# Sixteen-head attention in four layers: projections dealt over other tokens, queries and keys prepared further ahead, and part of the clearing moved

## What was changed

In the 64-wide attention the norm, the transposes and the modulation of a group are done one group step earlier, so that a step begins with tokens already transposed; the second half of the value projection is moved up, ahead of the wait for the gated output. The loops run one iteration fewer, and two steps are written out behind them. In the 8-wide attentions the tokens are transposed 12 instead of 11 sequences ahead; the projections of a group, dealt 1-2-2 and the output projection over four sequences, are dealt 2-2-1-1; VectorE's work between the sequences is dealt to match; and the keys' parts are written to DRAM between the two halves of the queries' rows. The clearing of the third pair of stacks moves from VectorE in the setup to GpSimd at the start of layer 0. Fewer idle products keep TensorE busy: 2 instead of 4 in the setup, and 5 instead of 6 and 6 instead of 8 ahead of the first scores.

```diff
@@ -218,7 +218,7 @@
                              start=True, stop=True).then_inc(s.mod_mm, 1)
             pe.wait_ge(s.made, 10)
             pe.wait_ge(s.rows_in, 16)
-            keep_running(nc, m, idle_ps[:], 4)
+            keep_running(nc, m, idle_ps[:], 2)
 
         @block.vector
         def _(dve):
@@ -226,8 +226,6 @@
             for p in range(2):
                 nc.vector.memset(m.k_stack[p][:], 0.0)
                 nc.vector.memset(m.top[p][:], 0.0)
-            nc.vector.memset(m.k_stack[2][:], 0.0)
-            nc.vector.memset(m.q_stack[2][:], 1.0)
 
             dve.wait_ge(s.mask_in, 32)
             nc.vector.tensor_scalar(valid[:, 0, :], mask0[:], 0.0, None, ALU.not_equal).then_inc(s.chain, 1)
@@ -338,7 +336,7 @@
     wq, wk, wv, wo = (w[:, D * i:D * (i + 1)] for i in range(4))
     a, b_ = (m.a1, m.b1) if layer else (m.a0, m.b0)
     out_bias = m.rows[:, D * ROWS.index(f"l{layer}_bo"):][:, 0:D]
-    AHEAD = 2 * G + G - 1
+    AHEAD = 3 * G
     with ExitStack() as ctx:
         ph = f"att{layer}"
         sb, ps = alloc(ctx, nc, ph)
@@ -364,7 +362,7 @@
         m_ps = [ps(f"m_ps{i}") for i in range(2)]
         s = sems(ctx, nc, ph, "square", "dev", "guard", "rstd", "shift", "xn", "xt", "ht", "q_mm", "k_mm", "qf", "kf",
                  "split", "split0", "full0", "rotary_in", "q_swap_mm", "k_swap_mm", "q_turn", "k_turn", "full", "q_split", "k_split",
-                 "q_out", "k_out", "stack0", "stack1", "stack2", "v_mm", "v",
+                 "q_out", "k_out", "cleared", "stack0", "stack1", "stack2", "v_mm", "v",
                  "s_mm", "s_free", "top_mm", "top_t", "t_mm", "t_free",
                  "o_mm", "o_sb", "o_turned", "recip", "mixed", "mixed_turned", "ot", "out_mm", "biased", "x", "bn", "stats")
         stack = s.stack0, s.stack1, s.stack2
@@ -382,10 +380,10 @@
                     sp.dma_start(k_stack[u % STACKS][KS * r:KS * r + 1, :, :],
                                  mask.unsqueeze(1).to_broadcast([1, HJ, G * T])).then_inc(stack[u % STACKS], 16)
 
-            def rows(scratch, dst, side, done):
+            def rows(scratch, dst, side, done, halves):
                 src = scratch.rearrange("s (d r j) t -> (s d) r (j t)", d=DH, r=2)
                 to = dst[:].rearrange("r j t -> r (j t)")
-                for r in range(2):
+                for r in halves:
                     row = KS * r + 1
                     for run in RUNS:
                         first, n = run[side], DH * run[2]
@@ -393,6 +391,8 @@
                         row += n
 
             for u in range(STACKS):
+                if u == 2 and layer == 0:
+                    sp.wait_ge(s.cleared, 2)
                 masks(u)
             for u in range(NG):
                 p, c = u % 2, u % STACKS
@@ -408,16 +408,20 @@
                     sp.wait_ge(s.t_mm, 2 * G * (u - STACKS + 1))
                     masks(u)
                 sp.wait_ge(s.q_out, 16 * (u + 1))
-                rows(qs, q_stack[c], 0, stack[c])
+                rows(qs, q_stack[c], 0, stack[c], (0,))
                 if u > 0:
                     sp.wait_ge(s.k_split, u + 1)
                     sp.dma_start(ks.rearrange("s p t -> p s t"), k_parts[:]).then_inc(s.k_out, 16)
+                rows(qs, q_stack[c], 0, stack[c], (1,))
                 sp.wait_ge(s.k_out, 16 * (u + 1))
-                rows(ks, k_stack[c], 1, stack[c])
+                rows(ks, k_stack[c], 1, stack[c], range(2))
 
         @block.gpsimd
         def _(pool):
             done = 0
+            if layer == 0:
+                nc.gpsimd.memset(k_stack[2][:], 0.0).then_inc(s.cleared, 1)
+                nc.gpsimd.memset(q_stack[2][:], 1.0).then_inc(s.cleared, 1)
 
             def split(u, value, parts, at, value_sem, turn, turn_sem, out_sem, done_sem):
                 nonlocal done
@@ -515,7 +519,7 @@
                 modulate(k)
                 if k + G < AHEAD:
                     norm(k + G)
-                if not rotate and k % G == G - 1:
+                if not rotate and k < 2 * G and k % G == G - 1:
                     evacuate(k // G, 0)
                     evacuate(k // G, 1)
             norm(AHEAD)
@@ -526,13 +530,11 @@
                     products(n - 1)
                 if n > 2:
                     by_channel(n - 3)
-                if not rotate and g + 2 < NG and b == 1:
-                    evacuate(g + 2, 0)
                 exps(n, 1)
                 if k < NB:
                     modulate(k)
-                if not rotate and g + 2 < NG and b == 1:
-                    evacuate(g + 2, 1)
+                if not rotate and g + 2 < NG and b < 2:
+                    evacuate(g + 2, b)
                 if k + 1 < NB:
                     norm(k + 1)
             products(NB - 1)
@@ -638,16 +640,20 @@
                 dve.wait_ge(s.bn, (2 * g + 2) * G)
                 nc.vector.tensor_copy(m.stats[:, G * g:G * (g + 1), :], bn[:, :, 0:2]).then_inc(s.stats, 1)
 
+            TURNS = [(0, 0), (1, 1), (1, 0), (2, 1)]
+
             def between(g, b, slot):
 
-                if b == 0 and g > 1:
-                    (stats_out, stats_in)[slot](g - 2)
-                if b in (1, 2) and rotate and g + 2 < NG:
-                    rotated(g + 2, 2 * b - 1 - slot)
-                if b == 3 and slot == 1 and g + 2 < NG:
+                if rotate and g + 2 < NG and (b, slot) in TURNS:
+                    rotated(g + 2, TURNS.index((b, slot)))
+                if (b, slot) == (2, 0) and g + 2 < NG:
                     values(g + 2)
-                if b == 3 and slot == 0 and g > 0:
+                if (b, slot) == (3, 0) and g > 0:
                     residual(g - 1)
+                if (b, slot) == (0, 1) and g > 1:
+                    stats_in(g - 2)
+                if (b, slot) == (3, 1) and g > 1:
+                    stats_out(g - 2)
 
             for u in range(2):
                 if rotate:
@@ -827,7 +833,7 @@
                     project(u, which)
             for k in range(2 * G, AHEAD):
                 transposed(k)
-            keep_running(nc, m, s_ps[:, 0:BANK], 8 if layer else 6)
+            keep_running(nc, m, s_ps[:, 0:BANK], 6 if layer else 5)
             scores(0, 0)
             scores(0, 1)
             turn_tops(0)
@@ -849,16 +855,14 @@
                 if n + 2 < NB:
                     scores(n + 2, 0)
                 scores_by_key(n, 1)
-                if b == 1 and front:
-                    project(g + 2, 1 if rotate else 2)
-                if b == 2 and front:
-                    project(g + 2, 3)
+                if b < 3 and front:
+                    project(g + 2, 2 * b)
                 if b == 3 and g > 0:
                     project_out(g - 1)
                 if n + AHEAD < NB:
                     transposed(n + AHEAD)
-                if b < 3 and front and (rotate or b != 1):
-                    project(g + 2, 2 * b)
+                if b < 2 and front and rotate:
+                    project(g + 2, 2 * b + 1)
             turn_mixed(NB - 3)
             weighted(NB - 1)
             turn_products(NB - 2)
@@ -1649,12 +1653,11 @@
                                          scale=SCALE64).then_inc(t_free[c % 2], 1)
 
             def step(g, p, more):
+                if more:
+                    modulate(g + 1)
                 for b in range(G3):
                     n = g * G3 + b
-                    exps(n, b, (0,))
-                    if more and b == 0:
-                        modulate(g + 1)
-                    exps(n, b, (1,))
+                    exps(n, b, (0, 1))
                     if more:
                         evacuate(g + 1, 1 - p, *((0, NJ) if b == 0 else (NJ, NJ + 2 * G3)))
                     exps(n, b, (2, 3))
@@ -1664,9 +1667,11 @@
             modulate(0)
             evacuate(0, 0, 0, NJ + 2 * G3)
             step(0, 0, True)
-            with act.Fori(0, NG3 // 2 - 1) as i:
+            with act.Fori(0, NG3 // 2 - 2) as i:
                 step(2 * i + 1, 1, True)
                 step(2 * i + 2, 0, True)
+            step(NG3 - 3, 1, True)
+            step(NG3 - 2, 0, True)
             step(NG3 - 1, 1, False)
             prepare(nc, m, ACT.Sqrt)
 
@@ -1722,12 +1727,10 @@
                 dve.wait_ge(s.x, g + 1)
                 token_stats(nc, dve, bn, s.bn, s.stats, m.x, m.stats, g, G3)
 
-            def step(g, more):
+            def step(g, more, front):
                 for b in range(G3):
                     n, first = g * G3 + b, isinstance(g, int) and g == 0
                     follows = b == 0 or more
-                    if more and b == 0:
-                        norm(g + 1)
                     if not first:
                         divide(n - 2, b, 1)
                     if b == 1 or not first:
@@ -1744,6 +1747,8 @@
                         stats(g - 1)
                     if follows:
                         top_by_head(n + 1, 1 - b)
+                    if front and b == 1:
+                        norm(g + 2)
 
```

(36 more changed lines are left out.)

## The program it belongs to

```python
# layer 0: HD = 8, 16 heads
h = layer_norm(x) * g * (1 + scale) + shift          # scale, shift from cond
q, k, v = split_heads(h @ wq + bq), split_heads(h @ wk + bk), split_heads(h @ wv + bv)
q, k = rotary(q), rotary(k)
scores = where(mask, einsum('bhqd,bhkd->bhqk', q, k) / sqrt(HD), -inf)
x = x + merge(softmax(scores) @ v) @ wo + bo
x = x + gelu(norm2(x) @ ff_w1 + ff_b1) @ ff_w2 + ff_b2
# layer 3: DH = 64, 16 heads, no mask
h = layer_norm(x) * (1 + sc_msa) + sh_msa
q, k, v = split_heads(h @ W_qkv)
x = x + g_msa * (merge(softmax(q @ k.T / 8) @ v) @ W_out + b_out)
x = x + g_mlp * (gelu(modulate(layer_norm(x)) @ W1 + b1) @ W2 + b2)
```

## The kernel as it stood

| | |
|---|---|
| median of 3 runs | 1324.66 us (1322.02 to 1327.72) |
| profiled execution | 1321.08 us, span 1319.4 us, mean granted clock 0.969 |
| PE busy | 1142.5 us, 87% |
| PE weight loads busy | 793.5 us, 60% |
| DVE busy | 746.0 us, 57% |
| ACT busy | 668.8 us, 51% |
| POOL busy | 287.3 us, 22% |

### Its profile

The page is one execution under the profiler, slowest core; times in us unless marked ns, Lnnn a source line. Parts: engine busy times, 40 slices in busy tenths (PEclk is TensorE's granted clock), DMA queues, the critical chain, the costliest instruction groups (busy, mean ns, idle before and its releaser), DMA issues. The chain is left out here.

```text
span 1319.4 us, 31973 instructions
## 1 busy us (share of the span) xinstructions
PE 1142.5 (87%) x12058; PEld 793.5 (60%) x12058; DVE 746.0 (57%) x1641; ACT 668.8 (51%) x1209; POOL 287.3 (22%) x314
## 2 busy tenths in 40 slices
PE   4689888798688987899786799999999999998698
PEld 2256666466356665466574466676666666666466
DVE  7368877424257775444697445555555555556422
ACT  1256655554367765333678455544454554553263
POOL 6434442010334520100646100000000000000131
PEclk9789999899789999999999999999999999999899
DMA  6544543000545550000100311111111111111101
GB/s 207 149 109 101 121 105 67 1 1 1 111 108 123 120 124 2 0 1 1 65 1 1 128 34 33 32 38 39 34 32 32 32 35 41 36 32 35 30 25 40
DMA packets 41462, 73.53 MB, mean 56 GB/s; under 512 B 8144, under 2 KB 29072, under 8 KB 37776
## 3 DMA queue, kind: packets, MB, share of 16 engines
q1 hardware_dynamic: 40880, 71.17, 21.8%
q10 hardware_dynamic: 480, 0.96, 0.2%
HBM read 40.59 MB, written 14.73 MB: 42 GB/s over the span
## 5 line engine op out<-in xcount | busy, mean ns | idle before, releaser
L597 DVE TENSOR_REDUCE top<-att_s_ps 128x8 f32<-128x1024 f32 x128 | 156.0, 1219 | 61.0 <-PE att_s_ps L745 60.7
L1790 PE MATMUL att_m_ps<-att_ht,w 128*128 128x256 f32 x512 | 121.0, 390 | 13.3 <-ACT att_ht L1625 13.3
L1648 ACT ACTIVATE att_probs<-att_t_ps 128x512 f32<-128x512 f32 x128 | 71.4, 599 | 83.4 <-PE att_t_ps L1834 83.4
L1790 PEld LDWEIGHTS att_m_ps<-att_ht,w 128*128 128x128 f32 x512 | 89.3, 189 | 36.9 <-ACT att_ht L1625 14.4
L1632 ACT COPY att_qk<-att_m_ps 128x512 f32<-128x512 f32 x128 | 75.1, 586 | 68.5 <-PE att_m_ps L1790 68.5
L1709 DVE RECIPROCAL att_recip<-att_sum_ps 128x512 f32<-128x512 f32 x32 | 107.3, 3352 | 2.5 <-PE att_sum_ps L1858 1.0
L508 ACT ACTIVATE att_probs<-att_t_ps,all_masked_cols 128x1024 f32<-128x1024 f32 x64 | 71.3, 1115 | 71.5 <-PE att_t_ps L774 71.1
L1830 PEld LDWEIGHTS att_t_ps<-att_qk 64*128 64x128 f32 x1024 | 77.8, 187 | 44.9 <-issue 28.3
L506 ACT ACTIVATE att_probs<-att_t_ps,all_masked_cols 128x1024 f32<-128x1024 f32 x64 | 71.3, 1115 | 58.8 <-PE att_t_ps L774 58.7
L1608 POOL TENSOR_TENSOR tokens<-tokens,att_gated_bias 128x256 f32 (+1 forms) x16 | 11.8, 735 | 406.1 <-DVE att_xn L308 406.0
L1830 PE MATMUL att_t_ps<-att_qk 64*128 64x128 f32 x1024 | 95.3, 304 | 0.4 <-DVE att_top_t L1693 0.4
(11 more groups left out here) (252 smaller groups left out, 2319.2 us busy)
## 6 DMA issues: line engine op xcount, KB each, us to landing
att_spread<-att_recip SPq DMA_DIRECT2D x256, 64.0 KB, 2.0
q_scratch<-att_q_parts SPq DMA_DIRECT2D x16, 384.0 KB, 2.5
k_scratch<-att_k_parts SPq DMA_DIRECT2D x16, 384.0 KB, 6.1
q_stack<-q_scratch SPq DMA_DIRECT2D x32, 192.0 KB
k_stack<-k_scratch SPq DMA_DIRECT2D x32, 192.0 KB
q_stack<-q_scratch SPq DMA_DIRECT2D x32, 128.0 KB
k_stack<-k_scratch SPq DMA_DIRECT2D x32, 128.0 KB
gates_l<-gate_scratch SPq DMA_DIRECT2D x1, 4096.0 KB, 11.9
```

Of the source, the lines that this page charges most:

```text
L597: nc.vector.tensor_reduce(top[n % 2][:].rearrange("p (r k) -> p r k", r=2)[:, :, QUAD * half:QUAD * (half + 1)], s_ps[:].rearrange("p (r h ...
L1648: nc.scalar.activation(probs[b][:, BANK * c:BANK * (c + 1)], t_ps[c % 2][:], ACT.Exp, scale=SCALE64).then_inc(t_free[c % 2], 1)
L1790: last = nc.tensor.matmul(m_ps[i % 2][:, C * k:C * (k + 1)], m.w3[:, at:at + 128], ht[:], start=True, stop=True)
```

## On the chip

New time over old: 0.9691, so faster.

The change took the kernel from 1323.34 to 1282.45 us (medians of four runs each), a ratio of 0.9691 (0.9644 to 0.9738). The profiled execution took 1280.17 us, its span 1278.4 us at a mean granted clock of 0.977.

The account below looks back on a forecast made before the run. The prediction took TensorE to set the pace in the 64-wide attention. Savings of 13 (64-wide) + 6 and 5 (8-wide layers 0 and 1) + 4 (setup) = 28 us gave 1297 us, range 1285 to 1311 us.

Parts of the forecast that it names:

- The step that failed: 8-wide attentions: waits for fourth tokens and keys' rows go, part returns as maxima waits; 6 us layer 0, 5 us layer 1.
- The 64-wide layer: 64-wide attention: waits for modulated tokens and gated output go, 0.82 and 0.38 us a group, 0.3 us returns; 13 us.
- The setup: Setup: VectorE loses clearings of 1.76 and 3.47 us; if the tokens have landed, it ends about 4 us earlier.
- The strongest rival: 64-wide groups: late division and maxima cost over 1.2 us each; layers' first scores start at low clock; 1332 us; slower 0.04.

## Looking back

### Why the prediction was right on the side and too small in size

The kernel became 40.9 us faster, 1323.34 to 1282.45 us, where 28 us less and a range of 1285 to 1311 us had been predicted. The side was right; the time fell below the range.

**The main cause.** Of the 41 us by which the two profiled executions differ, 26.2 came in the two 8-wide layers, where TensorE's work hardly changed and its waiting went. In five steady groups of each layer its idle time fell from 11.2 to 2.1 us (layer 0) and from 8.8 to 2.7 us (layer 1), and the groups from 111.0 to 100.6 and from 100.2 to 93.2 us. With the tokens transposed 12 sequences ahead as the only change there, layer 1's five groups took 94.4 us, 5.8 of the 6.9 us; layer 0's took 106.9 us. With only the keys' parts written earlier, layer 0's took 106.4 us and layer 1's 100.2 us. With both, and the clearings moved out of the setup, they took 102.2 and 94.1 us. The rest, 1.5 and 0.9 us, came with the new dealing of the projections and of VectorE's work, which was not run by itself.

**The step that failed: "Part comes back as waits for the maxima ... I count 6 us in layer 0 and 5 us in layer 1."** The prediction had rightly named the waits that would go: 1.0 us for the fourth token of each of six groups, and some for the keys' rows. Its sum for them was too small: the two layers gave 15.2 and 11.1 us, 10.4 and 6.9 us of it in the five steady groups. First, it took several microseconds back with no row for them, and hardly anything came back: in the steady groups TensorE's waits for maxima rose from 0.2 to 1.6 us in layer 0 and from 0.6 to 0.9 us in layer 1. Second, two waits were left out or netted away: the 4.0 us for the keys' rows in those five groups of layer 0 (the six token waits alone make up the 6 us counted), and the short waits of the transposes for VectorE's mixed products (1.3 and 2.3 us). All waits of TensorE in the five groups summed to 10.8 us before and 1.6 us after in layer 0, and to 7.9 and 0.9 us in layer 1; the groups became 10.4 and 6.9 us shorter. So here the waits of the engine that sets the pace could nearly be added up. The prediction also gave the rows' earlier landing to the earlier projections alone; the order of the writes does it too, as with it alone no wait for rows was left, and with the new dealing and the old order 0.7 us.

Third, a layer's first group gave 1.7 and 2.6 us, more than its one token wait of 1.1 to 1.2 us. With tokens 12 ahead alone the first sequence, the same 56 products, went from 7.24 to 5.69 us in layer 0 and from 7.36 to 5.38 us in layer 1: TensorE's idle time fell by 1.15 us in each, and its busy time by 0.40 and 0.82 us, at granted clocks of 0.53 for 0.52 and 0.56 for 0.50. Why the busy time fell with the wait was not shown, and a first group's time goes with the clock in any case: with only the writes reordered it became 1.0 and 0.8 us longer, its last three sequences at granted clocks of 0.94 for 1.00 and 0.90 for 0.96.

**What is not settled.** The stretches behind the steady groups gave another 2.0 and 0.6 us (group 6) and about 1 us a layer (group 7 and the end), and most of these 4.7 us go with the clock. In group 6 of layer 0 TensorE was busy for 16.31 us at a granted clock of 0.92 before; in every other kernel the same 345 products took 14.6 to 15.0 us at 1.00. From the first exponentials of a layer's last sequence to its end, every kernel took 12.9 to 13.1 us where the granted clock was 1.00, 14.0 to 14.2 us at 0.88 and 15.1 us at 0.77, whichever parts of the change it had. What sets the clock in these stretches, and so how much of this the change earned, was not tested; nor was what raises the clock earlier in the first group.

**The 64-wide layer: the mechanism was right, the give-back too small.** Predicted were 1.2 us a group from the two waits, of which 0.3 us would return, 13 us in all. The stage fell by 10.7 us, a steady group by (61.12 - 59.67) / 2 = 0.72 us. So 0.48 us returned: the norm, which now stands just before TensorE wants it, is waited for 0.45 us a group. Each part alone gave 0.45 us (value projection moved) and 0.55 us (tokens a step ahead), 1.0 us together; alone, the second shows a norm wait of only 0.17 us. The moved value products reach VectorE later (it waits 2.2 us a group for them, where it waited 0.7 us with the tokens a step ahead alone), and the maxima, the token statistics and then the norm stand behind them in VectorE's order. The prediction named that collision and priced it too low, at 0.3 us a group without a row.

**The setup: the size was right, the working only in part.** About 4 us were predicted and 3.8 us came; a kernel that moved the clearings but kept all idle products also ended its setup at 26.32 us, so the clearings were on the path and the idle products were not. But of the 5.2 us of clearings it counted 4 with one reserve, that the tokens have landed, and VectorE did not wait for them. What held the gain down was not named: the mask work began 6.4 us earlier and then took 7.8 instead of 5.1 us. So the size came out partly by luck. Fewer idle products ahead of the first scores show no gain: over all the kernels measured, with their old numbers the first exponentials came 39.8 to 41.2 us into layer 0 and 34.9 to 35.1 us into layer 1, with the new ones 40.2 to 41.2 and 35.1 to 36.1 us.

**The strongest rival did not happen.** It feared that later value products would cost every 64-wide group over 1.2 us; they cost about 0.28 us (a norm wait of 0.45 us, less the 0.17 us without them). It also feared first scores at the low clock: the first sequence of layers 0 and 1 did run near that level, but before the change too (0.52 and 0.50, and 0.64 in both after it). Its 1332 us were not worked out.

### What to carry to other kernels

Where one engine is busy for about 90% of a stage and its order is fixed, list all its waits in one steady stretch and add them up: here the sum of the waits that went (9.2 and 7.0 us) came close to the gain (10.4 and 6.9 us), and a rebate for waits that might come back needs a row that shows the other engine near its limit. Two cures for one wait do not add up (writing the keys' parts earlier gave 4.6 us alone and 1.0 us beside the rest of the change), so price the wait and not the cures. Compare steady groups, and look at the granted clock of the rest: the ends of an unchanged 64-wide layer differed by 3 us between two profiled executions, at other clocks.

### What the runs showed of the hardware

Taking 1.76 and 3.47 us of clearing (and 0.80 us of idle time between them) out of VectorE's queue in the setup gave less than it took out. VectorE's mask work began at 5.42 instead of 11.84 us, but the token statistics behind it at 13.18 instead of 16.95 us: the mask work met GpSimd's clearing of the query stacks, and two of its operations ran longer. VectorE after:

```profile
6.28 3.26 DVE L235 TENSOR_SCALAR setup_below<-setup_valid 32x256 f32<-32x256 f32 x1
9.57 3.49 DVE L237 CAST setup_mask_bias<-setup_below 32x128 bf16<-32x128 f32 x1
```

and before:

```profile
13.34 1.52 DVE L237 TENSOR_SCALAR setup_below<-setup_valid 32x256 f32<-32x256 f32 x1
14.89 1.95 DVE L239 CAST setup_mask_bias<-setup_below 32x128 bf16<-32x128 f32 x1
```

GpSimd's two clearings after, 3.5 us each:

```profile
5.89 7.11 POOL L178 MEMSET q_stack<- 128x4096 bf16 x2
```

The two slow operations end at 9.54 and 13.06 us, about where the first and the second clearing end (9.4 and 13.0 us). Before, too, they ran beside clearings of GpSimd, shorter ones of 1.94 and 1.80 us, and ended at 14.86 and 16.84 us, about where these ended (14.7 and 16.8 us). So 1.52 and 1.95 us are not their times alone either. The Trainium skill, "SBUF — State Buffer", section "SBUF: two separate sides", says that VectorE, in its two-port modes, and GpSimd lock a port pair for a whole instruction and the other blocks. The trace agrees, as all four operations end about when the clearing beside them ends; whether they ran in such a mode it does not show, and no run here moved GpSimd's clearing away to prove it.

The granted clock in the first sequence of layer 0 was 0.52, nearly the lower of its two levels, 1.2 GHz, behind 7.10 us in which TensorE was busy for 3.08 us; after, it was 0.64 behind 7.10 us with 2.92 us. In the steady groups before, with TensorE busy for 99.83 of 111.01 us, it was 1.00. What the clock costs shows at a layer's end: the same 111 products and what they wait for took 12.9 to 13.1 us at 1.00, 14.0 to 14.2 us at 0.88 and 15.1 us at 0.77.
